# Two accumulator banks in turn for the tower, a product ring of two banks, and the first two tiles' fields copied in three groups

## The chip, the cores and the metric

The kernel runs on one core of a Trainium2 chip. The metric is the device time of one execution in microseconds. Before the change it is 874.51 us, the median of 3 runs (871.94 to 874.99).

## What is computed

For 2048 samples with 39 categorical fields, each field's embedding (16 numbers) is looked up: `x` is (batch, 39, 16). A two-layer compressed interaction network and a small dense tower follow:

```python
for W in (W0, W1):              # (128, 39*39), (128, 128*39)
    inter = (x[:, :, None, :] * x_emb[:, None, :, :]).reshape(B, last * F, D)
    x = jnp.einsum('bid,hi->bhd', inter, W)
    outs.append(x.sum(axis=-1))
h = jnp.concatenate([*outs, dense_ctx], axis=1)   # 128 + 128 + 16
h = jnp.maximum(h @ W_top1 + b_top1, 0.0)         # 272 -> 512
h = jnp.maximum(h @ W_top2 + b_top2, 0.0)         # 512 -> 256
y = h @ W_top3                                    # 256 -> 1
```

## The kernel before

**Tiling.** There are 16 tiles of 128 samples; a tile has 4 blocks of 32 samples, and a block has 512 columns (32 samples x 16 numbers). Tiles go in pairs: an iteration is a pair, with 8 periods p = 0 to 7, one for each block. Iterations 0 and 7 are written out, 1 to 6 are a loop on each engine but SP.

**Engines and queues.** Every engine has its own program in a fixed order and meets the others through semaphores only. Work of three neighbouring blocks is in flight: in period p, PE works on block p, DVE and ACT prepare block p+1, and `turn` and `correlate` finish block p-1.

**From the ids to the operands.** POOL gathers fields with large tables by indirect DMA into `emb` (L380). The first 8 fields with small tables (14 for tiles 0 and 1) are looked up instead: SP loads the ids (`load_idb`, L286), DVE makes a one-hot matrix (`compare`, L532), PE multiplies it with the table (`look_up`, L667), DVE adds the parts into `emb` (`keep_looked`, L541). SP then copies the whole tile's `emb` to `eT` in DRAM, transposed, in chunks of 64 bytes (`put_fields`, L303, two DMAs), and reads it back with 20 DMAs for two blocks at a time (`load_ops`, L316) into the five operand tiles of `ops`. The first three count as early, the last two as late.

**A block.** DVE multiplies two operands into a bank of `ring` (`multiply`, L553), ACT copies it to `hi` in reduced precision (`high`, L394), DVE subtracts the two into `lo` (`low`, L558). There are six such chunks, in the order low(c), multiply(c+2); `multiply` waits until the `low` that last read its bank is done (`lo_ready`). The third chunk is followed by squares on ACT (L401, L402) and DVE (L562). PE does three matmuls per chunk into `px` (L692 to L694, after L687 for the squares); with transposes (`turn`, L702, L707) after the third chunk. ACT copies `xT`, makes `diag` (L468, four instructions) and goes on with the fourth chunk. PE's `correlate` (L720) multiplies the two into `mid`, ACT copies that to `gram`. `second` (L738) is the second interaction layer, 39 matmuls a tile, spread over the blocks by `OUT1`.

**The tower.** It runs once a pair, into the one bank `acc`, which `second` uses too. `tower(0)` comes in PE's program between a block's last chunk and `correlate`, `tower(1)` behind `correlate`. In period p=4 of the next iteration come both halves of the first dense layer (`first_dense`, L757, L759): half 0 in `tower(0)`, half 1 in `tower(1)`; half 1 waits until ACT (`first_relu`, L454, L455) and DVE (`h1l`, L637) have emptied the bank. In p=5, `second_dense` (L768) is in `tower(0)` and `third_dense` (L775) in `tower(1)`, with ACT's relu L485 between them. ACT copies `y` in p=6. `second` for the first tile of a pair waits for `y`, for the second tile until z1 (`z1h` on ACT, `z1l` on DVE, L630) of the first has left the bank.

**The start.** SP's order is: ids and weights, the ids of (tile 0, group 0), (0, 1), (1, 0), `put_fields(0)`, `load_ops` for blocks 0 and 1, ids of (1, 1), `load_ops` for blocks 2 and 3, ids of tile 2, `w1T` (2.5 MB), `put_fields(1)`. The second look-up of tile 1 lies in periods 0 and 1 of DVE and PE.

Of the kernel before, what the change touches and what calls it, by code (L numbers as in the profile page):

```python
# [7 lines left out]
ACT = mybir.ActivationFunctionType  # L8
# [8 lines left out]
P = 128  # L17
# [24 lines left out]
RING = 3  # L42
# [8 lines left out]
TAIL = 7  # L51
HB = 2
HALVES = BLOCKS // HB
PH = PB // HB
# [7 lines left out]
L1_AT, L2_AT, L3_AT = (12, 12), 13, 13  # L62
# [65 lines left out]
def build(nc, dram, tables, out):  # L128
# [18 lines left out]
    def landed(it, n, tile):  # L147

        return count(it, 16 * (F - LOOK), 16 * (F - LOOK) * (tile // 2 + 1)) - 16 * (S - LOOK)

    with ExitStack() as ctx:
# [56 lines left out]
        acc = ps("acc", [P, COLS])  # L208
# [30 lines left out]

        eT_in = [sem(f"eT_in{n}") for n in range(2)]  # L240
# [27 lines left out]
        block = ctx.enter_context(nc.Block())  # L268

        @block.sync  # L270
        def _(sp):
# [22 lines left out]
            def put_fields(it, t):  # L294
# [7 lines left out]
                for at, m in ((0, F), (F, WRAP)):  # L302
                    sp.dma_start(eT[n, at:at + m, :].rearrange("f (b d) -> b f d", d=D), emb[:, n, 0:m, :]).then_inc(eT_in[n], 16)  # L303

            def load_ops(it, h):

                n, b = h // HALVES % 2, h % 2
                wait(sp, eT_in[n], count(it, 32, 32 * (h // HALVES // 2 + 1)))
# [64 lines left out]
        def _(pool):  # L373
            def gather(it, n):

                wait(pool, eT_in[n], count(it, 32, 0))
                wait(pool, ids_in[n], count(it, 16, 16))
                pool.sem_inc(gather_open, 1)
                for f in range(first_field(it, n), F):
# [3 lines left out]
                    ).then_inc(gathered[n], 16)  # L383
# [8 lines left out]
        def _(act):  # L392
# [29 lines left out]
            copy(wsq[P // 2:2 * F, :], raw["wsq"][P // 2:2 * F, :]).then_inc(wsq_done, 1)  # L422
            square(0, 0)
# [3 lines left out]
            def period(it, p):  # L427
# [7 lines left out]
                for n, at in enumerate(Z1_AT):  # L435
                    mlp, s = of_pair(it, p, at + 1)
                    if mlp:
                        wait(act, out1_done, count(it, PAIR, PAIR * s + n + 1))
                        copy(z1h[:, n, :], acc[:, 0:TB]).then_inc(z1_hi, 1)
                mlp, s = of_pair(it, p, L3_AT + 1)  # L440
                if mlp:
                    wait(act, l3_done, count(it, 1, s + 1))
                    wait(act, stored, count(it, 16, 16 * s))
                    copy(y[:, :], acc[0:1, 0:ROWS2]).then_inc(y_ready, 1)
# [4 lines left out]
                def first_relu(s, half):  # L449
                    wait(act, l1_done, count(it, 2, 2 * s + half + 1))  # L450
                    for a in range(2):
                        m = 2 * half + a
                        at = acc[:, a * ROWS2:(a + 1) * ROWS2]
# [425 lines left out]
```

## Time and profile before

| | |
|---|---|
| median of 3 runs | 874.51 us |
| the profiled execution | 874.48 us |
| its span, first to last instruction | 872.6 us |
| busy: PE, DVE, ACT, POOL | 704.9, 606.8, 545.0, 498.1 us |
| PE waiting for the tower's `h1l` at L768 | 39.5 us, 8 times |
| DVE waiting for operands (`ops<-eT`) | 40.0 us, 4 times |

The profile is of one execution. Times are microseconds from the start of the span; L numbers are lines of the kernel before. A timeline lists each engine's instructions in order; "[2.75 <-DVE h1l L637]" says that the engine stood idle for 2.75 us before the instruction and that this DVE instruction released it. The chain of waits follows the work that ended last backwards. On ACT and DVE an instruction's duration is longer than the distance between two starts, as neighbours overlap a little.

### The profile page before, as it was taken

What the parts mean: (1) busy time and instruction counts of PE and PEld (TensorE: products, weight loads), DVE (VectorE), ACT (ScalarE), POOL (GpSimd) and SP (SyncE); (2) the same over time, 40 slices, a digit from 0 to 9 for tenths busy, and PEclk for the clock granted to TensorE, in tenths of its full rate; (3) what the DMA queues carried; (4) which work ended last, traced back from release to release, by engine and by line L of the source; (5) the groups of instructions that cost most, each with busy time, mean ns of one, the idle gap of its engine ahead of it and who ended that gap; (6) DMA issues with size and microseconds to landing.
All of it is one profiled execution on the core that took longest, in us unless ns stands there. A gap on an engine that the chain in (4) does not pass through costs nothing.

```text
span 872.6 us, 16735 instructions
## 1 busy us (share of the span) xinstructions
PE 704.9 (81%) x5568; PEld 602.1 (69%) x5568; DVE 606.8 (70%) x1061; ACT 545.0 (62%) x1163; POOL 498.1 (57%) x488
## 2 busy tenths in 40 slices
PE   1206747999699987999799978998799969998796
PEld 1205535888588776877688867887688858887685
DVE  4409679798768876798578867787579866876510
ACT  3005557777577665777477675777577765876642
POOL 6777877777777777557773777467672740000000
PEclk9999969999899998999799999999899989998899
DMA  6195998587728785787738694879539782853000
GB/s 166 28 173 137 190 218 153 132 147 164 136 59 146 164 137 119 137 158 140 140 67 145 163 126 108 150 146 155 139 76 146 161 128 61 150 159 87 5 1 1
DMA packets 208029, 109.45 MB, mean 125 GB/s; under 512 B 175218, under 2 KB 184623, under 8 KB 207868
## 3 DMA queue, kind: packets, MB, share of 16 engines
q1 hardware_dynamic: 192508, 105.04, 58.6%
q0 software_dynamic: 15488, 4.00, 6.2%
q8 instruction: 17, 0.28, 0.1%
q14 instruction: 16, 0.13, 0.1%
HBM read 99.00 MB, written 9.97 MB: 125 GB/s over the span
## 4 chain that ended last, share of the span: by engine, by line
PE 47%; DVE 20%; ACT 12%; issue 10%; DMA 5%; POOL 3%; SPq 2%; ACTq 0%; DVEq 0%; POOLq 0%
PE acc L738 13%; PE mid L720 7%; DVE ring L553 7%; DVE lo L558 7%; PE px L692 5%; PE px L693 5%; PE px L694 5%; PE acc L768 4%; ACT hi L394 4%; DVE onehot L532 4%; POOL emb L380 3%; ACT diag L468 3%; DMA eT<-emb 3%; PE acc L757 2%; DMA ops<-eT 2%
## 5 line engine op out<-in xcount | busy, mean ns | idle before, releaser
L380 POOL DMA_INDIRECT emb<-in_tbl,idx x484 | 497.9, 1029 | 211.2 <-issue 146.8
L558 DVE TENSOR_TENSOR lo<-ring,hi 128x512 fp32r<-128x512 f32 x384 | 262.6, 684 | 170.0 <-ACT hi L394 169.6
L394 ACT ACTIVATE hi<-ring 128x512 fp32r<-128x512 f32 x384 | 229.2, 599 | 178.8 <-DVE ring L553 102.9
L553 DVE TENSOR_TENSOR ring<-ops 128x512 f32<-128x512 f32 x384 | 264.2, 688 | 40.0 <-DMA ops<-eT 40.0
L692 PE MATMUL px<-hi,w0h 128*128 128x512 f32 x384 | 160.9, 419 | 5.6 <-DVE lo L558 5.6
L738 PE MATMUL acc<-gram,w1T 128*128 128x128 f32 x1248 | 158.6, 278 | 0.8 <-DVE z1l L630 0.8
L738 PEld LDWEIGHTS acc<-gram,w1T 128*128 128x128 f32 x1248 | 149.6, 191 | 12.2 <-issue 8.7
L693 PE MATMUL px<-hi,w0l 128*128 128x512 f32 x384 | 153.6, 400 | 0.0
L694 PE MATMUL px<-lo,w0h 128*128 128x512 f32 x384 | 152.2, 396 | 0.0
L720 PE MATMUL mid<-diag,xT 64*128 64x160 f32 x1024 | 88.5, 312 | 26.6 <-DVE emb L541 14.1
L394 ACT ACTIVATE gram<-mid 128x960 f32<-128x960 f32 (+1 forms) x128 | 83.2, 707 | 27.0 <-PE mid L720 27.0
L720 PEld LDWEIGHTS mid<-diag,xT 64*128 64x128 f32 x1024 | 73.4, 190 | 37.0 <-issue 31.6
L692 PEld LDWEIGHTS px<-hi,w0h 128*128 128x128 f32 x384 | 74.5, 194 | 19.9 <-DVE lo L558 6.0
L694 PEld LDWEIGHTS px<-lo,w0h 128*128 128x128 f32 x384 | 74.1, 193 | 16.9
L693 PEld LDWEIGHTS px<-hi,w0l 128*128 128x128 f32 x384 | 74.6, 194 | 14.1
L468 ACT ACTIVATE diag<-mid,c 128x156 f32<-128x156 f32 x256 | 77.4, 384 | 0.0
L532 DVE TENSOR_SCALAR onehot<-idb,c 125x1024 bf16<-125x1024 f16 (+1 forms) x144 | 61.7, 473 | 4.0 <-DMA idb<-in_idsT 4.0
L687 PE MATMUL px<-sq,wsq 117*128 117x512 f32 x64 | 32.0, 501 | 35.9 <-DVE sq L562 35.2
L401 ACT ACTIVATE sq<-ops 117x512 fp32r<-117x512 f32 x64 | 39.9, 623 | 31.6 <-DMA ops<-eT 31.6
L768 PE MATMUL acc<-h1h,wt2h 128*128 128x256 f32 x64 | 25.5, 399 | 39.5 <-DVE h1l L637 39.5
L667 PE MATMUL mid<-tparts,onehot 125*128 125x48 bf16 x1024 | 31.2, 188 | 28.1 <-DVE tparts L573 18.2
L667 PEld LDWEIGHTS mid<-tparts,onehot 125*128 125x128 bf16 x1024 | 29.5, 99 | 29.4 <-DVE tparts L573 18.2
(67 smaller groups left out, 646.6 us busy)
## 6 DMA issues: line engine op xcount, KB each, us to landing
ops<-eT SPq DMA_DIRECT2D x480, 156.0 KB
emb<-in_tbl,idx POOLq DMA_INDIRECT x484
ops<-eT SPq DMA_DIRECT2D x160, 44.0 KB
eT<-emb SPq DMA_DIRECT2D x16, 312.0 KB, 10.7
eT<-emb SPq DMA_DIRECT2D x16, 296.0 KB, 13.6
idb<-in_idsT SPq DMA_DIRECT2D x16, 256.0 KB
w1T<-in_W1T SPq DMA_DIRECT2D x1, 2496.0 KB, 10.8
gram<-in_W_top SPq DMA_DIRECT2D x2, 512.0 KB, 9.9
```

What stands on the lines that cost most here:

```text
L380: pool.indirect_dma_start(out=emb[:, n, f, :], out_offset=None, in_=tables[f], in_offset=bass.IndirectOffsetOnAxis(ap=idx[:, n, f:f + 1], ...
L394: return act.activation(dst, src, ACT.Copy)
L468: op = act.activation(diag[:, k % 2, :, b, 0:F], src, ACT.Copy, scale=own[:, b:b + 1])
L532: op = dve.tensor_scalar(onehot[0:KT, c, 0:n], idb[0:KT, 0:n], numb[0:KT, c:c + 1], None, ALU.is_equal)
L553: dve.tensor_tensor(ring[c % RING][:, :], ops[:, b, n, columns(k)], ops[:, b, m, columns(k)], ALU.mult).then_inc(product, 1)
L558: dve.tensor_tensor(lo[:, c, :], ring[c % RING][:, :], hi[:, c, :].bitcast(F32), ALU.subtract).then_inc(lo_ready, 1)
L667: op = pe.matmul(mid[:, 2, n * D * PARTS:(n + 1) * D * PARTS], onehot[0:KT, c, n * TB:(n + 1) * TB], tparts[g][0][:, n, c, :, :].rearrange ...
L692: pe.matmul(px[:, :], w0h[:, c, :], hi[:, c, :], start=False, stop=False)
L693: pe.matmul(px[:, :], w0l[:, c, :], hi[:, c, :], start=False, stop=False)
L694: pe.matmul(px[:, :], w0h[:, c, :], lo[:, c, :], start=False, stop=(c == CH - 1)).then_inc(layer0, 1)
L720: op = pe.matmul(mid[:, bank, at * QB * J:(at + 1) * QB * J], xT[rows, g, :], diag[rows, j % 2, g, :, :], start=True, stop=True)
L738: op = pe.matmul(acc[:, 0:TB], w1T[:, j, :], gram[:, t % 2, j, :], start=(j == 0), stop=(j == F - 1))
```

## The change

- `ring` has two banks instead of three, so `multiply(c+2)` waits for the `low(c)` directly in front of it. The freed bank makes a second `acc`.
- The tower takes the two banks in turn: `second` of a pair's first tile, half 0 of the first layer and the second layer use `acc[0]`; the second tile, half 1 and the third layer `acc[1]`. Half 1 no longer waits for `h1l`, and the second tile no longer for z1. `h1l` of both halves is now in DVE's period 5 (after chunks 1 and 4), the second layer in p=5 behind `correlate`, its relu on ACT in p=6 ahead of `xT`, the third layer in p=6, the copy of `y` in p=7. `TAIL` is 8.
- For tiles 0 and 1 the fields are copied to `eT` in three groups, each when its fields are there. The ids of (1, 1) and of tile 2 are loaded ahead of the first copy, and the whole second look-up of tile 1 is done ahead of block 0's products.
- Block 0's operands are loaded alone (12 DMAs on SP, 8 on ACT), those of block 1 after them.

```diff
-RING = 3
+RING = 2
...
-TAIL = 7
+TAIL = 8
...
+GROUPED = [range(0, 14), range(14, 27), range(27, F)]
...
-L1_AT, L2_AT, L3_AT = (12, 12), 13, 13
+L1_AT, L2_AT, L3_AT = 12, 13, 14
...
-        acc = ps("acc", [P, COLS])
+        acc = [ps(f"acc{n}", [P, COLS]) for n in range(2)]
...
+        def first_ops(eng, m):
+            r = 0
+            for first, rows in zip(RUNS[m], LENGTHS):
+                eng.dma_start(ops[r:r + rows, 0, m, 0:COLS], eT[0, first:first + rows, 0:COLS]).then_inc(first_early if m < EARLY else first_late, 16)
+                r += rows
...
+                put_rows(n, range(F))
+            def put_rows(n, fields):
+                for at, a, e in ((0, fields[0], fields[-1] + 1), (F, fields[0], min(fields[-1] + 1, WRAP))):
+                    sp.dma_start(eT[n, at + a:at + e, :].rearrange("f (b d) -> b f d", d=D), emb[:, n, a:e, :]).then_inc(eT_in[n], 16)
+            def put_first(n):
+                sp.wait_ge(look_kept, lookups(0, n + 1))
+                put_rows(n, GROUPED[0])
+                sp.wait_ge(first_gathered[n], 16 * len(GROUPED[1]))
+                put_rows(n, GROUPED[1])
+                sp.wait_ge(gathered[n], landed(0, n, n))
+                put_rows(n, GROUPED[2])
...
-            put_fields(0, 0)
+            load_idb(0, 1, 1)
+            load_idb(0, 2, 0)
+            put_first(0)
             load_ids(0, 2)
-            load_ops(0, 0)
-            load_idb(0, 1, 1)
+            sp.wait_ge(eT_in[0], put(0, 1))
+            for m in (2, 1, 4):
+                first_ops(sp, m)
+            for m in (2, 0, 1, 3, 4):
+                r = 0
+                for first, rows in zip(RUNS[m], LENGTHS):
+                    sp.dma_start(ops[r:r + rows, 0, m, COLS:2 * COLS], eT[0, first:first + rows, COLS:2 * COLS]).then_inc(early_in[0] if m < EARLY else late_in[0], 16)
+                    r += rows
             load_ops(0, 1)
-            load_idb(0, 2, 0)
             sp.dma_start(w1T[:, :, :].rearrange("p j h -> p (j h)"), dram["W1T"]).then_inc(w1_in, 16)
-            put_fields(0, 1)
+            put_first(1)
...
             def square(it, k):
                 h, b, uses = half_of(k)
-                if k % HB == 0:
+                if isinstance(it, int) and it * PB + k == 0:
+                    act.wait_ge(first_early, RUNS_EARLY)
+                elif k % HB == 0 or isinstance(it, int) and it * PB + k == 1:
                     wait(act, early_in[b], count(it, RUNS_EARLY * PH // 2, RUNS_EARLY * uses))
...
             copy(wsq[P // 2:2 * F, :], raw["wsq"][P // 2:2 * F, :]).then_inc(wsq_done, 1)
+            act.wait_ge(eT_in[0], put(0, 1))
+            for m in (0, 3):
+                first_ops(act, m)
             square(0, 0)
...
-                mlp, s = of_pair(it, p, L1_AT[1] + 1)
+                mlp, s = of_pair(it, p, L1_AT + 1)
                 if mlp:
                     first_relu(s, 1)
+                mlp, s = of_pair(it, p, L2_AT + 1)
+                if mlp:
+                    wait(act, l2_done, count(it, 1, s + 1))
+                    wait(act, stored, count(it, 16, 16 * s))
+                    for m in range(N2 // P):
+                        op = act.activation(h2[:, m, :], acc[0][:, m * ROWS2:(m + 1) * ROWS2], ACT.Relu, bias=bt2[:, m:m + 1])
+                    op.then_inc(h2_ready, 1)
...
-                mlp, s = of_pair(it, p, L1_AT[0])
+                mlp, s = of_pair(it, p, L1_AT)
                 if mlp:
                     first_relu(s, 0)
-                mlp, s = of_pair(it, p, L2_AT)
-                if mlp:
-                    wait(act, l2_done, count(it, 1, s + 1))
-                    for m in range(N2 // P):
-                        op = act.activation(h2[:, m, :], acc[:, m * ROWS2:(m + 1) * ROWS2], ACT.Relu, bias=bt2[:, m:m + 1])
-                    op.then_inc(h2_ready, 1)
...
-            compare(0, 1, 0, range(C))
-            keep_looked(0, 1, 0)
+            for g in range(len(SPANS)):
+                compare(0, 1, g, range(C))
+                keep_looked(0, 1, g)
...
-                        mlp, s = of_pair(it, p, L1_AT[half] + half)
-                        if mlp and c == (5, 3)[half]:
+                        mlp, s = of_pair(it, p, L1_AT + 1)
+                        if mlp and c == (1, 4)[half]:
                             wait(dve, h1_hi, count(it, 2, 2 * s + half + 1))
                             m = slice(2 * half, 2 * half + 2)
-                            dve.tensor_tensor(h1l[:, m, :], acc[:, :].rearrange("p (m b) -> p m b", b=ROWS2),
+                            dve.tensor_tensor(h1l[:, m, :], acc[half][:, :].rearrange("p (m b) -> p m b", b=ROWS2),
                                               h1h[:, m, :].bitcast(F32), ALU.subtract).then_inc(h1_lo, 1)
...
-                        if t % 2 == 0:
-                            wait(pe, y_ready, count(it, 1, t // 2))
-                        else:
-                            wait(pe, z1_lo, count(it, PAIR, t))
+                        wait(pe, (h2_ready, y_ready)[t % 2], count(it, 1, t // 2))
                     for j in range(j0, j1):
-                        op = pe.matmul(acc[:, 0:TB], w1T[:, j, :], gram[:, t % 2, j, :], start=(j == 0), stop=(j == F - 1))
+                        op = pe.matmul(acc[t % 2][:, 0:TB], w1T[:, j, :], gram[:, t % 2, j, :], start=(j == 0), stop=(j == F - 1))
                     if j1 == F:
                         op.then_inc(out1_done, 1)
...
-                    else:
-                        wait(pe, h1_lo, count(it, 2, 2 * s + 1))
                     for a in range(2):
                         w = slice((2 * half + a) * P, (2 * half + a + 1) * P)
-                        o = acc[:, a * ROWS2:(a + 1) * ROWS2]
+                        o = acc[half][:, a * ROWS2:(a + 1) * ROWS2]
...
-                    now, s = of_pair(it, p, L1_AT[place])
+                    now, s = of_pair(it, p, L1_AT)
                     if now:
                         first_dense(s, place)
                     now, s = of_pair(it, p, L2_AT)
-                    if now and place == 0:
+                    if now and place == 1:
                         second_dense(s)
                     now, s = of_pair(it, p, L3_AT)
                     if now and place == 1:
...
-                if isinstance(it, int) and it == 0 and p == 1:
-                    look_up(0, 1, 1)
```

## Rows read from the trace of the kernel before

**Rows 1.** The page: TensorE's granted clock in 40 slices, tenths of full speed.

```profile
PEclk9999969999899998999799999999899989998899
```

**Rows 2.** The list of waits: us in total, times, longest us.

```profile
DVE ring L553 <- DMA ops<-eT: 40.0, 4, 25.0
...
PE acc L768 <- DVE h1l L637: 39.5, 8, 5.6
```

**Rows 3.** PE's timeline, 404 to 489: start us, us, instruction, idle before it.

```profile
404.11 0.48 PE L687 MATMUL px<-sq,wsq 117*128 117x512 f32 x1
...
409.55 0.28 PE L757 MATMUL acc<-o0h,wt1h 128*128 128x256 f32 x1
...
411.32 1.36 PE L720 MATMUL mid<-diag,xT 64*128 64x160 f32 x16
415.43 0.39 PE L757 MATMUL acc<-o0h,wt1h 128*128 128x256 f32 x1 [2.75 <-DVE h1l L637]
...
448.45 0.48 PE L687 MATMUL px<-sq,wsq 117*128 117x512 f32 x1
...
458.20 0.48 PE L687 MATMUL px<-sq,wsq 117*128 117x512 f32 x1
...
488.02 1.36 PE L720 MATMUL mid<-diag,xT 64*128 64x160 f32 x16 [1.53 <-DVE emb L541]
```

**Rows 4.** The chain of waits, 427 to 437: start us, us, what.

```profile
429.53 4.96 PE acc L768 x24
434.49 1.29 PE mid L720 x16
435.78 0.95 PE acc L775 x4
```

**Rows 5.** DVE's timeline, 469 to 495, columns as in group 3.

```profile
469.80 0.69 DVE L558 TENSOR_TENSOR lo<-ring,hi 128x512 fp32r<-128x512 f32 x1 [0.91 <-ACT hi L394]
...
487.33 0.55 DVE L541 TENSOR_REDUCE emb<-mid 128x128 f32<-128x384 f32 x1
...
492.75 0.69 DVE L558 TENSOR_TENSOR lo<-ring,hi 128x512 fp32r<-128x512 f32 x1 [2.47 <-ACT hi L394]
493.35 0.69 DVE L553 TENSOR_TENSOR ring<-ops 128x512 f32<-128x512 f32 x1
494.07 0.49 DVE L625 TENSOR_TENSOR denseT<-dense,denseT 16x256 fp32r<-16x256 f32 x1
```

**Rows 6.** ACT's timeline, 421 to 427.

```profile
421.62 0.60 ACT L394 ACTIVATE hi<-ring 128x512 fp32r<-128x512 f32 x1 [0.44 <-DVE ring L553]
...
426.15 0.61 ACT L394 ACTIVATE hi<-ring 128x512 fp32r<-128x512 f32 x1
```

**Rows 7.** DVE's timeline, 28 to 113.

```profile
28.09 3.48 DVE L532 TENSOR_SCALAR onehot<-idb,c 125x1024 bf16<-125x1024 f16 x8
...
65.33 0.70 DVE L553 TENSOR_TENSOR ring<-ops 128x512 f32<-128x512 f32 x1 [3.02 <-DMA ops<-eT]
...
112.68 0.70 DVE L553 TENSOR_TENSOR ring<-ops 128x512 f32<-128x512 f32 x1 [10.01 <-DMA ops<-eT]
```

**Rows 8.** The chain of waits, 0 to 110, columns as in group 4.

```profile
41.22 8.38 DMA eT<-emb
...
86.27 16.12 DMA eT<-emb
```

**Rows 9.** SP's queue (timeline), 83 to 84.

```profile
83.49 0.43 SPq L342 DMA_DIRECT2D w1T<-in_W1T  x1
```

**Rows 10.** The chain of waits at the end, 846 to 862.

```profile
846.56 0.29 ACT z1h L394
...
847.31 8.96 PE acc L738 x78
...
858.81 0.13 PE acc L759
...
861.29 0.98 PE acc L757 x6
```

More of the change, by code:

```diff
@@ L147, in landed, with put @@
     def landed(it, n, tile):
-        return count(it, 16 * (F - LOOK), 16 * (F - LOOK) * (tile // 2 + 1)) - 16 * (S - LOOK)
+        return count(it, 16 * (F - LOOK), 16 * (F - LOOK) * (tile // 2)) + 16 * len(GROUPED[2])
+    def put(it, tiles):
+        return count(it, 32, 32 * tiles) + 32 * (len(GROUPED) - 1)
     with ExitStack() as ctx:
@@ L238, in build @@
         mlp_high, mlp_low, dense_hi, dense_lo = sem("mlp_high"), sem("mlp_low"), sem("dense_hi"), sem("dense_lo")
+        first_gathered = [sem(f"first_gathered{n}") for n in range(2)]
+        first_early, first_late = sem("first_early"), sem("first_late")
         eT_in = [sem(f"eT_in{n}") for n in range(2)]
@@ L374, in gather @@
             def gather(it, n):
-                wait(pool, eT_in[n], count(it, 32, 0))
+                wait(pool, eT_in[n], put(it, 0) if not isinstance(it, int) else 0)
                 wait(pool, ids_in[n], count(it, 16, 16))
@@ L438, in period @@
                         wait(act, out1_done, count(it, PAIR, PAIR * s + n + 1))
-                        copy(z1h[:, n, :], acc[:, 0:TB]).then_inc(z1_hi, 1)
+                        copy(z1h[:, n, :], acc[n][:, 0:TB]).then_inc(z1_hi, 1)
                 mlp, s = of_pair(it, p, L3_AT + 1)
@@ L442, in period @@
                     wait(act, l3_done, count(it, 1, s + 1))
-                    wait(act, stored, count(it, 16, 16 * s))
-                    copy(y[:, :], acc[0:1, 0:ROWS2]).then_inc(y_ready, 1)
+                    copy(y[:, :], acc[1][0:1, 0:ROWS2]).then_inc(y_ready, 1)
                 if more:
@@ L452, in first_relu @@
                         m = 2 * half + a
-                        at = acc[:, a * ROWS2:(a + 1) * ROWS2]
+                        at = acc[half][:, a * ROWS2:(a + 1) * ROWS2]
                         act.activation(h1h[:, m, :], at, ACT.Relu, bias=bt1[:, m:m + 1])
@@ L539, in keep_looked @@
                 wait(dve, looked, lookups(it, t) + g + 1)
-                wait(dve, eT_in[t % 2], count(it, 32, 32 * (t // 2)))
+                if not isinstance(it, int) or it * PAIR + t >= PAIR:
+                    wait(dve, eT_in[t % 2], put(it, t // 2))
                 dve.tensor_reduce(emb[:, t % 2, span[0]:span[-1] + 1, :].rearrange("p f d -> p (f d)"),
@@ L547, in multiply @@
                 h, b, uses = half_of(k)
-                if k % HB == 0 and c == 0:
+                block_0, block_1 = (isinstance(it, int) and it * PB + k == one for one in range(2))
+                if c == 0 and block_0:
+                    dve.wait_ge(first_early, RUNS_EARLY)
+                elif c == 0 and (k % HB == 0 or block_1):
                     wait(dve, early_in[b], count(it, RUNS_EARLY * PH // 2, RUNS_EARLY * uses))
-                if k % HB == 0 and n == EARLY and m == 0:
+                if n == EARLY and m == 0 and block_0:
+                    dve.wait_ge(first_late, RUNS_LATE)
+                elif n == EARLY and m == 0 and (k % HB == 0 or block_1):
                     wait(dve, late_in[b], count(it, RUNS_LATE * PH // 2, RUNS_LATE * uses))
@@ L610, in period @@
                         make(it, k, c, after)
-                    if isinstance(it, int) and it == 0 and p == 0 and c >= 2:
-                        compare(0, 1, 1, range(2 * c - 4, 2 * c - 2))
-                    if isinstance(it, int) and it == 0 and p == 1 and c == 1:
-                        keep_looked(0, 1, 1)
                     hot_, t = ahead(it, p, 1)
@@ L669, in look_up @@
                 op.then_inc(looked, 1)
-            for t, g in ((0, 0), (0, 1), (1, 0)):
+            for t, g in ((0, 0), (0, 1), (1, 0), (1, 1)):
                 if t == 0:
@@ L767, in second_dense @@
                             for n, (wt, x) in enumerate(((wt2h, h1h), (wt2l, h1h), (wt2h, h1l))):
-                                op = pe.matmul(acc[:, m * ROWS2:(m + 1) * ROWS2], wt[:, c, w], x[:, c, :],
+                                op = pe.matmul(acc[0][:, m * ROWS2:(m + 1) * ROWS2], wt[:, c, w], x[:, c, :],
                                                start=(c + n == 0), stop=(c == N1 // P - 1 and n == 2))
@@ L774, in third_dense @@
                     for c in range(N2 // P):
-                        op = pe.matmul(acc[0:1, 0:ROWS2], wt3[:, c:c + 1], h2[:, c, :], start=(c == 0), stop=(c == N2 // P - 1))
+                        op = pe.matmul(acc[1][0:1, 0:ROWS2], wt3[:, c:c + 1], h2[:, c, :], start=(c == 0), stop=(c == N2 // P - 1))
                     op.then_inc(l3_done, 1)
```

10 lines of the change are left out of this document (3 added, 7 removed).

## The prediction, made before the result was known

> **What bounds the kernel now.** I read the page's busy lines and clock first, then the list of waits, then PE's timeline over one iteration (eight blocks, one pair of tiles), and last the chain of waits at the start and the end.
>
> The page shows TensorE's granted clock at full speed nearly everywhere [rows 1]. In the middle PE's queue sets the pace. A plain block, whose tower work is `second` (L738), takes 448.45 to 458.20 = 9.75 us [rows 3] and PE has no gap in it. The list of waits shows where PE stands still [rows 2]: L768 for `h1l`, 39.5 us in 8 times; the timeline adds L720, which waits 1.53 us for the looked-up rows (`emb`) at 488.02 [rows 3], once in each iteration with a look-up at p=2. The same iteration shows the tower in full: block p=4 starts at 404.11; the first half of the first dense layer runs 409.55 to 411.32; the second half waits for `h1l` until 415.43 because both use the one bank `acc` [rows 3]; the second layer waits until 429.53 and runs 4.96 us, 0.21 us a matmul where the first layer's 14 took 1.77, 0.13 each (the clock was at its lower level of 1.2 GHz after the idle time), and the third follows [rows 3, 4]; p=7 starts at 448.45. So p=4 to p=6 take 44.3 us.
>
> The start is set by transfers: DVE waits 40.0 us in 4 times for `ops` [rows 2], the last of the large ones for tile 1's first block, 10.01 us until 112.68 [rows 7]. In the chain of waits its cause is the copy of tile 1's fields to `eT`, 86.27 to 102.39 [rows 8]; it was issued behind the 2.5 MB of `w1T` [rows 9]. At the end there is only the tower's own chain [rows 10].
>
> **The change, part by part.** The profiled run took 874.48 us for a span of 872.6, 1.9 us around it, and the median is 874.51: I sum against the span and add 1.9.
>
> **Ring of two.** A product (L553) now writes the bank that the subtraction (L558) just in front of it on DVE has read, and waits for its semaphore; with three banks the wait was for the one before that, always past. No row of before shows a DVE instruction waiting for its immediate predecessor. The bounds: 492.75 to 493.35 is the normal start-to-start, 0.60 us, which is 0.09 less than the duration, so successors overlap. 494.07 starts 0.72 after 493.35, that is after its full 0.69 [rows 5]. The lower bound is 0 (it can't gain: nothing is removed), the upper 0.23: the 0.09 of overlap plus the 0.14 that PE needs from the end of `emb` at 487.88 to its start at 488.02, the longest handover in these rows [rows 3, 5]. I take 0.12, by the row that starts after its predecessor's end. All 384 products would be 46 us, but most lie under PE's 9.75: DVE's six pairs and square cost 7.8 us of a block, and it idles 0.91 before `low` at 469.80 [rows 5] and about as much before the fourth `low`, so 6 x 0.12 disappear there.
> The Trainium skill, "VectorE: DVE Perf Modes", section "The DRAIN you can't avoid", says that a semaphore after each DVE op costs nothing extra, as the next op waits for the pipe to empty anyway; its next section says that an op that is not held starts earlier. The rows agree with the second (0.60 against 0.69). By the first the ring would be free and the sum 842.
>
> It is not hidden where DVE has no gap: from 469.80 to `emb` at 487.33 (blocks p=1 and p=2, with the compares of L532) DVE is without idle time but for 0.65 us that ACT sets. Eight products lie in front of `emb`, L720 waits for `emb` already [rows 3, 5], so this adds 8 x 0.12 = 0.95 us per iteration, six iterations (the seventh has no look-up): **+5.7**. In the first iteration, whose blocks have no `second` to hide it, about three products a block over four blocks and the look-up: **+2**.
>
> **Two banks for the tower.** Walk with S4 = 404.11. The second half (1.77 on PE) no longer waits for `h1l`: S5 = 5.44 + 1.77 + 1.29 (L720) + 1.77 = S4 + 10.26, no low clock there (before: 13.5). What is late next? In p=5 ACT does the second half's relus between the third copy and the fourth: from copy 421.62 to 426.15 is 4.53 us with four relus [rows 6], the same insertion as now. DVE starts `low` 2.07 after S5 (1.85, and 0.2 for ACT's end of the gram copy), product 0.72, ACT's third copy 0.80 later, + 4.53, + 0.65: fourth `low` at S5 + 8.8. From there to the end of the second `h1l`, now at c=4: `low` 0.60, product 0.72, two compares 0.79, `low` 0.60, product 0.72, two compares 0.79, `h1l` 0.68 = 4.9. So the second layer starts at S5 + 13.7 = 428.06, only 1.5 us before today's 429.53: **the stall moves from the bank to DVE's and ACT's order**. PE idles 2.9 us before L720 and 4.1 after it, so I charge the 4.96 of the low clock again [rows 4]. S6 = 433.05.
> In p=6 ACT's two `h2` relus (0.75) come in front of xT and diag: fourth copy at S6 + 7.25, `low` + 7.9, product, `emb` done, L720 at S6 + 9.9; then 1.29, `second` 1.58 and the third layer, moved here, 0.95. S7 = S6 + 13.7 = 446.75 against 448.45: **1.7 us less** per iteration. `second` of the next tile waits for `h2` (S6 + 5.7) and needs it at S6 + 8.5: covered. Six times: **-10.2**. The last iteration has neither compares nor look-up in its way: the same walk gives S7 3.7 earlier: **-3.7**. The `y` copy moves one block on, 0.36 us on an idle ACT: nothing.
> End: tile 15's `second` has its own bank and doesn't wait for z1l (0.8 from the end of its twin), and the second half starts at 858.94 and not at 861.29 [rows 10]: its relus and its `h1l` then come 2.4 earlier: **-3.2** in all. One more period in the tail holds no work.
>
> **The start.** SP's order is now: load ids for (1,1), ids for tile 2, then the groups. The first waits for the compare that ends at 31.57 [rows 7]; the transfer took up to 3.9 us; the eight 768-wide compares are three quarters of 3.48 = 2.6, so groups 0 and 1 are issued at 38.3, not at 27. The gathers of group 2 land at 40.8, under the copy, so the copy of 8.4 us [rows 8] runs 39.5 to 48 with the ids' load beside it, against 49.60: 1.6 earlier. Then block 0 alone: half the bytes on two queues. Today all of `ops` is there at 65.33, 15.7 after `eT` [rows 7, 8]; half, with some 2 us of latency, 9: late part at 57, 8 us earlier. The other half keeps its pace and meets block 1. But tile 1's `eT` decides: SP is through with the second load at 69.5, issues w1T and the groups at once (look-ups are done, the gathers land at 72.6), behind ops bytes that flow until 75. w1T and the copy took 83.49 to 102.39 = 18.9; without latency 17: `eT` at 91.5, 10.9 earlier. `ops` follows 10.3 after it as today (102.39 to 112.68), at 101.8, while DVE is through with what it has at about 92.6: the wait stays near 9 us and only starts earlier. Block 4 starts **10.9 earlier**. The next gate is tile 2, whose copy is bound by POOL's gathers (1.25 us each, no earlier than today): its operands came 7 us before their need at block 8, and now come some 5 before it. The compares moved before block 0 cost nothing there, as DVE waited 25 us for `ops` [rows 2].
>
> Sum: -10.9 + 2 - 10.2 - 3.7 + 5.7 - 3.2 = -20.3: span 852.3, time **854.2**.
>
> **The rivals.**
> A. The ring is free (0 per product). For: a wait by the same queue could be met within the overlap. Against: 494.07. Then -5.7, -2 and 0.6 x 7 in the tower's walk fall off: 842.
> B. The start gives less: if the six smaller copies, the ids' load and w1T share the transfers worse than the two did, `eT` of tile 1 is there at 97, and 5 us are left: 860. For: the copy of 16.1 us beside w1T took twice the 8.4 of the one alone [rows 8].
> C. The clock: if p=2's longer wait (2.5 us) drops it as the 2.75 at 415.43 did, L720 and a block follow at the lower level, some 2 us in six iterations: 866. If instead the shorter stall of p=5 leaves it up, 2.1 less in seven: 840.
> D. Slower: DVE becomes the bound. One product costs x; at x the loss is about 95x (13 products on the path per iteration, and the first one) against 32 us of gains, so it decides from x = 0.34, where 6x also eats the 1.8 us of a plain block's idle. At x = 0.4: +38 - 32 + 22 (35 plain blocks x 0.63) = 902. Against: no handover in the rows is over 0.14, x over 0.23.
> E. No change: the tower's new order is late on ACT and DVE by as much as it wins (h1l a compare later each time), B and x = 0.2 together: 871.
>
> **How the numbers follow.** Forecast 0.46, A 0.19, B 0.12, C low clock 0.07, C high clock 0.05, D 0.06, E 0.05. The range 838 to 866 takes in A, B and both of C with x from 0 to 0.23 (862) and leaves out D and E. A measurement of this kernel tells 0.5% (4.4 us) from no change; below 870.1 is faster: 0.89; same 0.05; slower 0.06.
>
> **What would show it.** In the changed profile: products start 0.72 after their `low` (A: 0.60); no L757 waits for `h1l`; L768 waits about 4 us after L720; L720 at the look-up of p=2 waits 2.5 us, not 1.5; a plain block still 9.75; p=4 to p=6 together 42.6; DVE's waits for `ops` sum to about 28; first product at 54, block 4's at 102. I am wrong if plain blocks grow over 9.8 or block 4 isn't earlier than 107.

## The result, and the profile after

The changed kernel takes **854.6 us** in the median of 4 runs (853.9 to 855.5), the kernel before 874.3 beside it: a ratio of 0.978, 95% interval 0.976 to 0.980. The forecast was 854.2. The profiled run took 855.5 us for a span of 853.6, so the two spans differ by 19.0 us where 20.3 were forecast.

The page of the kernel after: span, TensorE's granted clock (against [rows 1]), and the groups of the subtraction (L605, before L558) and the product (L600, before L553).

```profile
span 853.6 us, 16758 instructions
...
PEclk9998789999799997999899998999899998999799
...
L605 DVE TENSOR_TENSOR lo<-ring,hi 128x512 fp32r<-128x512 f32 x384 | 263.1, 685 | 111.7 <-ACT hi L430 111.2
L600 DVE TENSOR_TENSOR ring<-ops 128x512 f32<-128x512 f32 x384 | 269.6, 702 | 44.7 <-DMA ops<-eT 26.9
```

The list of waits of the kernel after, against [rows 2]. L808 was L768, L764 was L720, L711 (the look-up) was L667.

```profile
PE mid L764 <- ACT diag L515: 34.7, 11, 5.6
...
DVE ring L600 <- DMA ops<-eT: 26.9, 4, 17.2
...
PE acc L808 <- DVE h1l L681: 25.8, 8, 4.1
...
PE mid L764 <- DVE emb L583: 23.3, 14, 3.1
PE mid L711 <- DVE onehot L573: 19.7, 11, 5.3
```

The waits for `ops` and for `h1l` fell, and the first dense layer (L797) no longer waits for `h1l`; before, its second half (L757) did so in 8 places, 21.9 us in all. What is left of it is 0.8 us at the end, once, for `z1l`, as before. Those for `diag`, `emb` and `onehot` rose from 12.6, 14.1 and 15.0 us. The change trades stalls at the bank and at the start for stalls on ACT's and DVE's order.

PE's timeline of the kernel after, 397 to 440 (p=4 to p=6 of one iteration), against [rows 3, 4].

```profile
397.35 0.48 PE L731 MATMUL px<-sq,wsq 117*128 117x512 f32 x1
...
404.57 1.36 PE L764 MATMUL mid<-diag,xT 64*128 64x160 f32 x16
405.86 0.39 PE L797 MATMUL acc<-o0h,wt1h 128*128 128x256 f32 x1
...
407.63 0.40 PE L731 MATMUL px<-sq,wsq 117*128 117x512 f32 x1
...
416.20 1.36 PE L764 MATMUL mid<-diag,xT 64*128 64x160 f32 x16 [3.04 <-ACT diag L515]
421.56 0.58 PE L808 MATMUL acc<-h1h,wt2h 128*128 128x256 f32 x1 [4.00 <-DVE h1l L681]
...
426.09 0.40 PE L731 MATMUL px<-sq,wsq 117*128 117x512 f32 x1
...
435.88 1.36 PE L764 MATMUL mid<-diag,xT 64*128 64x160 f32 x16 [1.26 <-DVE emb L583]
...
439.88 0.50 PE L731 MATMUL px<-sq,wsq 117*128 117x512 f32 x1
```

p=4 is 10.28 us long (forecast 10.26) with no wait at L797, p=5 ends 28.74 after S4 (28.94), p=6 42.53 after it (42.6). L808 waits 4.00 us and then needs 4.53, as its first 15 matmuls follow each other at 0.21 us, the lower clock.

Every block begins with L731 (L687 before), so the differences between its starts give the block lengths. Worked out so for each iteration:

```
             first block  iteration 0: p0..p7                             block 8   it. 1-6  last, to its p7
before             69.16   8.62 11.72 14.01 21.01  8.85  9.80 14.91 9.76   167.84    580.53   83.34
after              63.67   9.55 13.16 14.14 15.37  9.17 10.91 15.27 9.76   161.00    575.69   78.34
ring_only          72.13   9.21 13.08 14.65 20.58  9.16 11.60 14.58 10.05  175.04    593.87   83.94
start_only         65.97   8.45 14.63 12.18 17.62  9.15 10.95 13.76 9.75   162.46    578.84   80.43
tower_only         70.11   9.21 13.27 14.25 19.61  9.16 10.58 15.58 10.02  171.79    575.57   79.43
w1_late            66.38   9.54 10.00 14.60  9.05 10.65 11.74 14.66 10.00  156.62    574.64   78.58

one iteration (no.)  p0    p1    p2    p3    p4     p5     p6     p7    mean of 1-6: p4    p5     p6
before (4)          9.75  9.75 13.19  9.78 14.30  17.98  11.79  9.76               14.05  18.70  11.79
after (4)           9.76  9.74 14.28  9.77 10.28  18.34  13.79  9.78               10.28  18.52  13.80
ring_only (1)       9.77  9.75 14.28  9.79 13.94  19.49  12.05  9.75               14.30  19.34  12.05
h1l_c2 (3)          9.75  9.75 14.30  9.77 10.27  12.75  16.10  9.80               10.27  13.26  15.32
between (1)         9.75  9.75 13.14 10.08 10.30  18.29  13.47  9.78               10.30  17.91  13.25
relu_late (5)       9.75  9.74 14.27  9.75 10.28  12.03  17.37  9.78               10.28  12.31  16.66
three (1)           9.75  9.74 13.15 10.07 10.28  14.25  13.14  9.78               10.29  13.96  13.26
```

The kernel before has its shortest p=5 in the iteration shown (17.98 of 17.98 to 19.03), so p=4 to p=6 are better compared by the means: p=4 fell by 3.8, p=5 by 0.2, and p=6 rose by 2.0.

So the 19.0 us are: 6.8 up to block 8 (forecast 8.9), 4.8 in iterations 1 to 6 (4.5), 5.0 in the last one (3.7), and 2.3 behind it (3.2).

### The profile page after: what moved, and what is told of

Its sections match the earlier page's. It is cut to its first block, busy times and chain, and to the rows that moved or that the text cites. A ratio compares the mean times of both kernels' runs of the same rounds, so it can differ in the third digit from the quotient of the medians.

```text
span 853.6 us, 16758 instructions
## 1 busy us (share of the span) xinstructions
PE 701.3 (82%) x5568; PEld 599.1 (70%) x5568; DVE 641.9 (75%) x1061; ACT 541.6 (63%) x1163; POOL 498.5 (58%) x488
## 4 chain that ended last, share of the span: by engine, by line
PE 43%; DVE 21%; ACT 14%; issue 10%; SPq 5%; POOL 3%; DMA 3%; ACTq 0%; DVEq 0%; POOLq 0%
PE acc L780 13%; DVE lo L605 9%; PE mid L764 6%; PE px L736 5%; DVE ring L600 5%; PE acc L808 5%; PE px L737 4%; PE px L738 4%; ACT hi L430 4%; DVE onehot L573 4%; POOL emb L416 3%; ACT diag L515 3%; SPq L323 2%; SPq L345 2%; ACT sq L439 2%
## 5 line engine op out<-in xcount | busy, mean ns | idle before, releaser
L605 DVE TENSOR_TENSOR lo<-ring,hi 128x512 fp32r<-128x512 f32 x384 | 263.1, 685 | 111.7 <-ACT hi L430 111.2
L600 DVE TENSOR_TENSOR ring<-ops 128x512 f32<-128x512 f32 x384 | 269.6, 702 | 44.7 <-DMA ops<-eT 26.9
L780 PE MATMUL acc<-gram,w1T 128*128 128x128 f32 x1248 | 158.5, 278 | 0.2 <-ACT h L506 0.2
L780 PEld LDWEIGHTS acc<-gram,w1T 128*128 128x128 f32 x1248 | 149.4, 191 | 11.8 <-issue 8.3
L764 PE MATMUL mid<-diag,xT 64*128 64x160 f32 x1024 | 93.9, 326 | 57.9 <-ACT diag L515 34.7
L764 PEld LDWEIGHTS mid<-diag,xT 64*128 64x128 f32 x1024 | 78.1, 199 | 69.6 <-issue 64.9
L737 PEld LDWEIGHTS px<-hi,w0l 128*128 128x128 f32 x384 | 74.2, 193 | 14.2
L736 PEld LDWEIGHTS px<-hi,w0h 128*128 128x128 f32 x384 | 74.2, 193 | 14.1
L711 PE MATMUL mid<-tparts,onehot 125*128 125x48 bf16 x1024 | 30.5, 187 | 30.9 <-DVE tparts L620 17.9
L731 PE MATMUL px<-sq,wsq 117*128 117x512 f32 x64 | 31.6, 493 | 27.2 <-DVE sq L609 24.2
L711 PEld LDWEIGHTS mid<-tparts,onehot 125*128 125x128 bf16 x1024 | 28.8, 98 | 32.2 <-DVE tparts L620 17.9
L808 PE MATMUL acc<-h1h,wt2h 128*128 128x256 f32 x64 | 25.8, 403 | 25.8 <-DVE h1l L681 25.8
```

Source lines behind the costliest of these rows:

```text
L600: dve.tensor_tensor(ring[c % RING][:, :], ops[:, b, n, columns(k)], ops[:, b, m, columns(k)], ALU.mult).then_inc(product, 1)
L605: dve.tensor_tensor(lo[:, c, :], ring[c % RING][:, :], hi[:, c, :].bitcast(F32), ALU.subtract).then_inc(lo_ready, 1)
L736: pe.matmul(px[:, :], w0h[:, c, :], hi[:, c, :], start=False, stop=False)
L737: pe.matmul(px[:, :], w0l[:, c, :], hi[:, c, :], start=False, stop=False)
L764: op = pe.matmul(mid[:, bank, at * QB * J:(at + 1) * QB * J], xT[rows, g, :], diag[rows, j % 2, g, :, :], start=True, stop=True)
L780: op = pe.matmul(acc[t % 2][:, 0:TB], w1T[:, j, :], gram[:, t % 2, j, :], start=(j == 0), stop=(j == F - 1))
```

## The experiments

Each kernel ran beside the kernel before on the same chip; ratios are against that. A distance in us between two changed kernels compares medians of different chips (the kernel before took 874.3 to 876.9 beside them), and a few us of it can be noise.

**The ring alone.** The kernel before with one line changed.

```diff
-RING = 3
+RING = 2
```

> The kernel before with a ring of two banks and nothing else; the tower keeps its one bank and its places. Theory 1 (a product starts 0.72 instead of 0.60 after its subtraction, and only what has no idle time in front of it counts): about 1.1 us more at the look-up of p=2 in six iterations, some 0.9 in p=4 to p=6 of seven (three or four products on the way to each h1l, two to emb) and 2 in the first blocks: 6.6 + 6.5 + 2 = 15 us slower, about 889. Theory 2 (every product's 0.12 is paid): 384 x 0.12 = 46 us slower, 920. Theory 3 (the ring's price is hidden by PE nearly everywhere, the longer wait at p=2 has another cause): within 4 us of before.

Measured 896.1 us, ratio 1.022 (1.019 to 1.025), 20 us slower: the ring is not free, and it cost more than the 15 us expected. DVE's timeline of this kernel where it has no gap ahead of the look-up (p=2):

```profile
490.05 0.70 DVE L553 TENSOR_TENSOR ring<-ops 128x512 f32<-128x512 f32 x1
490.65 0.88 DVE L532 TENSOR_SCALAR onehot<-idb,c 125x1024 bf16<-125x1024 f16 x2
491.45 0.68 DVE L558 TENSOR_TENSOR lo<-ring,hi 128x512 fp32r<-128x512 f32 x1
492.17 0.70 DVE L553 TENSOR_TENSOR ring<-ops 128x512 f32<-128x512 f32 x1
```

The product starts 0.72 us after its subtraction (491.45 to 492.17), the next instruction 0.60 after the product. The Trainium skill, "VectorE: DVE Perf Modes", "The DRAIN you can't avoid", has a semaphore between two ops cost nothing extra; where the wait is for the instruction directly in front, these rows disagree by 0.12 us. The price of 384 products would be 46 us; the blocks show where it comes through: in each iteration p=2 grows by 1.1 and p=4 to p=6 by 1.1 together, 13.3 us in iterations 1 to 6, and 4.2 in the first iteration, where 2 were expected. The last iteration and the end add 2.1. The plain blocks stay at 9.75, as the walk said. The first block was 3.0 later too; that place moves by up to 3 us between profiles of the same start (below).

**The start alone**, with three ring banks and the tower of before: `GROUPED`, `put_first`, `first_ops` and the early look-up from the diff, and

```diff
 RING = 3
```

> The kernel before with the start of the changed one (three copy groups, block 0's operands alone on two queues, tile 1's second look-up first), with three ring banks and the old tower. Theory 1 (the start's gain is the earlier copy of tile 1's fields and survives to the end): block 4's first product waits until about 103, the late part until 109, 8.6 us earlier than before, and all of it is kept as the ring's 2 us of the first blocks fall off: 866. Rival (tile 2's gathers on POOL, which are not earlier, take it back at block 8): under 4 us, 871 or more.

Measured 867.0, ratio 0.991 (0.988 to 0.994), close to the 866 expected, but not all of it lies where the theory had it. Block 8 starts at 162.5 and not at 167.8, which is 5.4 of the 8.5 us between the two spans. Another 1.7 lie in iterations 1 to 6 and 2.9 in the last one, and the end takes 1.5 back. The three edits of the start (copy groups, block 0's operands alone, the early look-up) were not run one by one, so which of them brings how much is not shown.

**Ring and tower alone**, with the start of before.

```diff
-RING = 3
+RING = 2
...
-L1_AT, L2_AT, L3_AT = (12, 12), 13, 13
+L1_AT, L2_AT, L3_AT = 12, 13, 14
...
-        acc = ps("acc", [P, COLS])
+        acc = [ps(f"acc{n}", [P, COLS]) for n in range(2)]
...
```

> The kernel before with ring of two and the tower in two banks, and the old start. Theory 1 (the parts add up): 854.6 + 8.6 = 863. By my walk: steady iterations 4.8 less, the last 5.0 less, the end 2.3 less, the ring's price in the first blocks 2 more: 874.3 - 10.1 = 864. Rival (parts overlap: a later start hides the ring's price in the first blocks): 861.

Measured 865.9, ratio 0.990 (0.987 to 0.994). Start and tower give 0.9 and 1.0%, the whole change 2.2% (2.0 to 2.5): within their intervals they add up. Since the ring alone costs 2.2%, the two tower banks in themselves are worth some 3.2%: two thirds of what they bring is paid to the ring.

**Where the second `h1l` stands.** The prediction has the stall of p=5 move "to DVE's and ACT's order". In the kernel after the second `h1l` comes after the fifth chunk's work, two subtractions behind the fourth copy, which ACT makes late. One number puts it ahead of them:

```diff
-                        if mlp and c == (1, 4)[half]:
+                        if mlp and c == (1, 2)[half]:
```

> The changed kernel with the second h1l after chunk 2 of DVE's period 5 instead of chunk 4. Theory 1 (in the changed kernel L808 waits 4.0 us after L764 only because h1l stands behind two pairs and two compares on DVE, while its data are there at 414.4, in DVE's idle 0.66 us before the fourth subtraction): L808 starts directly after L764, 4.0 us earlier in six iterations and less in the last: 25.8 us of wait go, and about 829. If the shorter idle time also keeps the clock at its upper level through L808, 2.1 us more in seven iterations: 815. Rival (another wait takes its place: ACT's relu of half 1 comes no earlier, or the fourth subtraction is late by 0.6 and holds emb and lo in p=6): half of it, 842.

Measured 831.8, ratio 0.949 (0.946 to 0.952): 23 us below the kernel after, more than the whole change brought, and near the 829 of the first theory. PE's timeline of this kernel, 410 to 432:

```profile
410.88 1.36 PE L764 MATMUL mid<-diag,xT 64*128 64x160 f32 x16 [2.94 <-ACT diag L515]
412.17 0.39 PE L808 MATMUL acc<-h1h,wt2h 128*128 128x256 f32 x1
...
415.15 0.39 PE L731 MATMUL px<-sq,wsq 117*128 117x512 f32 x1
...
425.65 1.88 PE L764 MATMUL mid<-diag,xT 64*128 64x160 f32 x16 [2.01 <-DVE emb L583]
427.46 2.91 PE L780 MATMUL acc<-gram,w1T 128*128 128x128 f32 x14
```

L808 follows L764 at once and takes 2.98 instead of 4.53: p=5 falls from 18.3 to 12.7, 4.0 of wait and 1.5 of clock. But in four iterations of six p=6 gives 2.3 back: L764 waits 2.01 for `emb`, and it and L780 behind it run at the lower clock (2.91 against 1.83 for 14). In the other two L808 runs at the lower clock, p=5 is 14.2, and p=6 stays at 13.8. Stretches of this kernel (engine columns: busy us and instructions; then the granted clock, the DMA share, GB/s):

```profile
410.00:414.00 4.00, 3.12 (x31) 2.98 (x32) 3.91 (x8) 3.47 (x8) 2.97 (x4) 1.00 0.91 191
424.00:428.00 4.00, 2.35 (x18) 2.05 (x19) 3.83 (x7) 1.58 (x4) 2.83 (x3) 0.79 0.07 6
```

**Something between subtraction and product.** In the kernel after, with DVE's other work of a chunk (compares, squares, `emb`, `z1l`, `h1l`, `o0l`) put between `low(c)` and `multiply(c + 2)`:

```diff
             def make(it, k, c, more):
-                low(it, k, c)
                 if c + 2 < CH:
...
                     if more:
-                        if c == 3:
+                        low(it, k, c)
+                        if c == 2:
                             square_low(it, k)
-                        make(it, k, c, after)
...
+                    if more:
+                        make(it, k, c, after)
```

> The changed kernel with DVE's other work of a chunk (compares, emb, z1l, h1l, o0l, and the square's subtraction with chunk 2) between the chunk's subtraction and its product instead of behind both. Same instructions. Theory 1 (the 0.12 us is the product's wait for the instruction directly in front of it, and goes where another stands between): such products start 0.60 after their neighbour, five in p=1 and two in p=2; with emb one product earlier, p=2 falls from 14.3 by 1.2, p=6 by 0.7, p=5 by 0.8: 2.7 in six iterations and about 1 in the last, some 837. Theory 2 (the 0.12 is a price of writing the bank that was just read, whatever stands between): only emb and h1l one product earlier, 1.3 to 1.8 per iteration: 845. Theory 3 (what DVE saves, ACT's chain of the third copy, squares and diag takes): 850.

Measured 844.3, ratio 0.963 (0.959 to 0.968), 10 us below the kernel after. Its DVE timeline:

```profile
439.82 0.68 DVE L605 TENSOR_TENSOR lo<-ring,hi 128x512 fp32r<-128x512 f32 x1
440.42 0.67 DVE L609 TENSOR_TENSOR sq<-sqt,sq 39x512 fp32r<-39x512 f32 x1
441.02 0.68 DVE L600 TENSOR_TENSOR ring<-ops 128x512 f32<-128x512 f32 x1
442.43 0.69 DVE L605 TENSOR_TENSOR lo<-ring,hi 128x512 fp32r<-128x512 f32 x1 [0.72 <-ACT hi L430]
443.15 0.70 DVE L600 TENSOR_TENSOR ring<-ops 128x512 f32<-128x512 f32 x1
```

With the squares between, subtraction, square and product follow each other at 0.60 us; directly behind its subtraction the product again takes 0.72. Work and banks are the same and another neighbour stands between, so the rows show the price to be one of the immediate wait. By the time alone it would look otherwise: 844.3 is the 845 of the second theory, in which the price stays and only `emb` and `h1l` come one product earlier. That part is in the measured gain too, and no run separates the two. p=2 falls from 14.3 to 13.14, but p=3 pays 0.3 of it: p=2 and p=3 together take 23.2 us, against 24.1 in the kernel after and 22.95 with three banks. Of the tower, p=5 and p=6 give 0.6 each on average: 2.0 us an iteration in all. The gain is smaller than the 837 of the first theory.

**`w1T` behind the operands.** The kernel after, with its 2.5 MB load moved from ahead of tile 1's fields to behind tile 1's operands.

```diff
             load_ops(0, 1)
-            sp.dma_start(w1T[:, :, :].rearrange("p j h -> p (j h)"), dram["W1T"]).then_inc(w1_in, 16)
             put_first(1)
...
                     load_ops(it, k // HB)
+                if isinstance(it, int) and it == 0 and p == 1:
+                    sp.dma_start(w1T[:, :, :].rearrange("p j h -> p (j h)"), dram["W1T"]).then_inc(w1_in, 16)
```

> The changed kernel with the 2.5 MB load of w1T issued after the operands of tile 1's first two blocks instead of ahead of tile 1's field copy. Theory 1 (the copy, which lands at 93.6, is held by w1T's bytes): it lands some 6 us earlier, the waits of 4.7 and 2.7 us before block 4's products go, block 4 starts 5 to 7 us earlier; if POOL's gathers of tile 2 don't take it back, 848 to 850. Rival (the 12 us that the third part of the copy's issue takes are the copy's own chunks of 64 bytes and the landing of the gathers): under 2 us, 853; or the gain is lost at block 8 to tile 2, 854.

Measured 848.2, ratio 0.968 (0.964 to 0.972), 6 us below the kernel after. SP's queue in the kernel after, then in this one:

```profile
70.65 0.37 SPq L378 DMA_DIRECT2D w1T<-in_W1T  x1
71.07 19.12 SPq L323 DMA_DIRECT2D eT<-emb  x6
...
93.62 6.36 SPq L345 DMA_DIRECT2D ops<-eT  x16
```

```profile
72.13 11.86 SPq L323 DMA_DIRECT2D eT<-emb  x6
...
87.26 7.98 SPq L345 DMA_DIRECT2D ops<-eT  x20
95.29 0.36 SPq L387 DMA_DIRECT2D w1T<-in_W1T  x1
```

Without `w1T` beside it SP is through with the groups in 11.9 and not 19.1 us. Block p=3 of the first iteration falls from 15.4 to 9.05, and the two blocks behind it take 2.3 of the 6.3 back. p=1 falls by 3.2 too (in the kernel after DVE waits 2.40 us for `ops` at 79.85, here it doesn't), while the first block starts 2.7 later. In all block 8 starts 4.4 us earlier.

**ACT's relus behind `diag`.** On top of the earlier `h1l`, the second half's relus moved from ahead of the `xT` and `diag` copies to behind them.

```diff
-                mlp, s = of_pair(it, p, L1_AT + 1)
-                if mlp:
-                    first_relu(s, 1)
...
                     op.then_inc(diag_ready, 1)
+                mlp, s = of_pair(it, p, L1_AT + 1)
+                if mlp:
+                    first_relu(s, 1)
```

> As h1l_c2, and ACT's relus of half 1 stand behind diag instead of ahead of xT. Theory (in p=5 PE waits 2.9 us at L764 for diag, of which the four relus' 1.43 are the cause, and then h1l is the next to be late by 0.6): L808 starts 0.8 earlier in seven iterations, about 826. Rival (h1l, now 1 us later on DVE, pushes the fourth subtraction and with it lo and emb of p=6 back by as much): 831.

A miss: 835.9, ratio 0.956 (0.951 to 0.961), where 826 was expected. The kernel without the edit has 0.949 (0.946 to 0.952): the intervals touch and the two profiled spans are 831.5 and 830.7, so the edit brings nothing, and that it costs 4 us is not shown. In iterations 1 to 6 the trace is 5.5 us longer than without it, in the last one 4.0 shorter. p=5 fell by 0.7 as forecast, but p=6 rose from 16.1 to 17.4 and p=2 in two iterations from 14.3 to 15.6. PE's timeline of this kernel, the p=6 behind a short p=5:

```profile
423.74 2.51 PE L764 MATMUL mid<-diag,xT 64*128 64x160 f32 x16 [2.40 <-DVE emb L583]
426.18 2.26 PE L780 MATMUL acc<-gram,w1T 128*128 128x128 f32 x14
```

L764 waits 2.40 us for `emb` and then runs at the lower clock, 2.51 and not 1.36. I had costed the edit on ACT and left out DVE: what p=5 saves, PE waits for `emb` in p=6.

**The edits together.** `all_four` has the four edits above (no diff of its own), `three` leaves the relus where the kernel after has them, and `three_h2` is `three` with the two `h2` relus moved behind `diag` in p=6:

```diff
-                mlp, s = of_pair(it, p, L2_AT + 1)
-                if mlp:
...
                     op.then_inc(diag_ready, 1)
+                mlp, s = of_pair(it, p, L2_AT + 1)
+                if mlp:
...
```

> The changed kernel with all four edits: the second h1l after chunk 2, the relus behind diag, DVE's other work between subtraction and product, and w1T late. If the gains add: 832 - 5 (relu_late) - 6 x 1.9 (p=2 and p=6 of between; its part in p=5 is gone with h1l's wait) - 5 (w1_late) = 810. If they overlap at PE's own length (a plain block 9.75, PE's work of an iteration 82.5) it can't be below about 800.

> The kernel after with three edits: the second h1l one place earlier, the added DVE work between the low part and the product, and the w1T load behind the first block loads of period 1. ScalarE's order is that of the kernel after. With all four edits (the relus of half 1 behind the diagonal copies as the fourth) the median was 811.5 us. The fourth edit alone, on top of the earlier h1l, gave 835.9 us against 831.8 without it. If what it gave back there (a lower TensorE clock and a wait for emb in the block behind, 2.1 us of block against 0.7 saved) is there beside the other two edits too, this kernel is the fastest of all, about 807 to 809 us; if the fourth edit's 0.7 us per iteration holds once the other two have moved emb, this one takes 811.5 + 7 * 0.7 = about 816 us.

> The kernel before this one in the list, and in addition ScalarE's two relus into h2 stand behind the diagonal copies. The blocks p6 then have the diagonals 0.8 us earlier (two relus of about 0.4 us each), and with them the copies that the subtractions wait for. If the block is set by that chain, 7 iterations * 0.8 = 5 us less than the kernel before this one in the list; if it is set by emb on DVE and by the lower clock there, no change within 1.5 us.

Measured 811.5 (0.927, 0.922 to 0.931), 810.4 (0.925, 0.922 to 0.928) and 809.3 (0.924, 0.921 to 0.927): no difference between them that a run can tell. So both moves on ACT are worth nothing here. In `all_four` p=5 is 12.0 to 12.1 in five iterations of six and p=6 mostly 14.9 or 16.5; in `three` p=5 is 12.7 to 15.5 and p=6 13.1 to 13.6. In `three_h2` p=6 is 13.1 to 13.6 as well: what L767 no longer waits there (0.6 to 1.1 us for `emb` in `three`), L783 waits (0.3 to 0.7) for the relus that now come later, so that block is not set by `diag`. The 810 expected for `all_four` counted 5 us for its relus, which these runs don't show; the number came out by luck in that term. All three beat the kernel after by some 44 us and the kernel before by 65.

## Why the prediction held, and which of its steps did not

- **The ring at 0.12 us: held.** 0.72 in the rows of the ring alone, and 0.60 in `between` where something stands in the middle. Rival A (free, 842) fell with 896.1 for the ring alone. D asked for 0.34 or more and fell too. (By the prediction's own 95 us per us of price, the 0.23 of its upper bound gives about 865, not 862; the range holds it either way.)
- **Eight products ahead of the look-up, +0.95: the size was 1.11, the place partly wrong.** The prediction had L764's wait grow from 1.53 to 2.5. PE's timeline of the kernel after, p=2:

```profile
377.63 1.78 PE L711 MATMUL mid<-tparts,onehot 125*128 125x48 bf16 x64 [1.08 <-DVE onehot L573]
...
384.71 1.36 PE L764 MATMUL mid<-diag,xT 64*128 64x160 f32 x16 [1.79 <-DVE emb L583]
```

  In the trace of before L667 waits 0.15 at that place and L720 1.53. The delay is met first at the look-up, which waits for the compares that stand behind the same products (+0.93), and only 0.26 of it is new at L764. I walked DVE to `emb` and left out the earlier reader. The count was short too: the trace of before has ten products between 469.80 and 487.33, not eight.
- **p=4 to p=6, 1.7 less: 1.95 on average.** S5, S6 and S7 came within 0.2 us of the walk; the mean of the six differs a little because the iterations vary, before from 44.1 to 45.2 and after from 42.3 to 43.2. L808's 24 matmuls take 4.5 to 5.5 in them, before's L768 4.4 to 5.5. The stall did move from the bank to DVE's and ACT's order, and `h1l_c2` shows it: one position on DVE takes the 4.00 us away.
- **The last iteration, -3.7: -5.0.** Its p=4 to p=6 gave 3.8. The other 1.2 is p=3, 10.96 before and 9.74 after, which no step of the prediction had. ACT's timeline of the kernel before shows what sets it:

```profile
780.07 0.42 ACT L394 ACTIVATE denseT<-dense 80x256 fp32r<-80x256 f32 x1 [2.12 <-DMA dense<-in_denseT]
```

  SP issues the load of `dense` behind tile 15's operands, and these wait for the copy of tile 15's fields. ACT, held by the load, makes `diag` late, and L720 waits 1.14 us for it. The kernel after has no such wait (the time from the issue of the copy to the operands' issue is 13.1 us there, 14.7 before), `start_only` has one of 0.80 that PE does not feel (9.75), `tower_only` one of 1.97 (11.25), `ring_only` one of 2.71 (12.0). So 1.2 of the 5.0 us came with the transfers and not with the tower.
- **The start, -10.9 + 2: -6.8.** The step that failed is the pace of tile 1's fields beside `w1T`, taken at 17 us of transfer: SP's groups ended at 90.2 (71.07 + 19.12), and the operands were issued at 93.62, 8.8 earlier than before and not 10.9. DVE's timeline of the kernel after, against [rows 7]:

```profile
57.13 1.30 DVE L600 TENSOR_TENSOR ring<-ops 128x512 f32<-128x512 f32 x2 [17.18 <-DMA ops<-eT]
...
103.23 0.70 DVE L600 TENSOR_TENSOR ring<-ops 128x512 f32<-128x512 f32 x1 [4.69 <-DMA ops<-eT]
```

  The first product came at 57.13 (forecast 54), block 4's at 103.23 (102), and up to block 8 the ring cost 2.6 where 2 was forecast (9.45 earlier in, 6.84 out). The first product also came 9.2 us after the fields of tile 0 were in `eT` (47.93), where 6 were forecast and 10.35 passed before; block 4 did not feel it, as it found 4.69 us of wait instead of the 9 forecast. Rival B's mechanism, six copies and `w1T` sharing the transfers worse, is thus in part what happened, and `w1_late` shows its price. The place is also less steady than one profile tells: `start_only`, `h1l_c2`, `between` and `relu_late` have this same start and block 8 at 162.5 to 163.7, against 161.0; the two kernels with a ring of two and the start of before have it at 171.8 and 175.0. By these the start alone is worth 5.4 us with a ring of three (167.8 to 162.5) and 8 to 14 with a ring of two (171.8 or 175.0 to between 161.0 and 163.7); its size is not settled better than that.
- **The end, -3.2: -2.3.** The chain of waits of the kernel after:

```profile
844.55 0.70 DVE h1l L681
845.26 0.04 issue
845.30 4.48 PE acc L808 x24
```

  The 24 matmuls took 3.15 in the trace of before, at the full clock, and I carried that over; here the first 14 follow each other at 0.21 us, the lower clock. The wait ahead of them is 2.36 us in both.
- **The clock in the middle: as forecast, but not tested at p=2.** C asked for p=2's wait to reach 2.5 us and drop the clock; the wait came to 1.79, so its condition never arose, and L764 at 384.71 runs at full speed. (In `h1l_c2` and `relu_late` waits of 2.0 and 2.4 us for `emb` in p=6 did have matmuls at the lower clock behind them.) L808 in p=5 ran at the lower clock, as charged, in 4.53 and not 4.96.
- **The total came nearer than its terms, by luck:** start 2.1 short, end 0.9 short, last iteration 1.3 over, iterations 0.3 over (the look-up 1.0 dearer than forecast, the tower 1.5 better, the other blocks 0.2 worse).

What stays open: what decides whether, and how soon, the clock falls at the stall ahead of L764 in p=5.

## What to carry to other kernels

A buffer taken from a ring isn't free where it makes an instruction wait for the one in front of it on its engine: put independent work between the two, and the price goes. When a bank or buffer is doubled to remove a wait, walk to the next late thing and cost its place at once; here one position in DVE's order was worth more than the whole change. A delay on an engine has to be charged at the first reader on its path, and an edit that closes a gap at one place has to be followed to the end of the next two blocks, where the gap may come back with a lower clock.

## What the runs showed that was not expected

The same wait can leave TensorE at either clock, and the fall can come at once or later. PE's timeline of `three`, the same place in three iterations:

```profile
307.17 1.36 PE L767 MATMUL mid<-diag,xT 64*128 64x160 f32 x16 [2.94 <-ACT diag L516]
...
396.23 1.36 PE L767 MATMUL mid<-diag,xT 64*128 64x160 f32 x16 [2.91 <-ACT diag L516]
...
487.19 2.51 PE L767 MATMUL mid<-diag,xT 64*128 64x160 f32 x16 [2.94 <-ACT diag L516]
```

The 24 matmuls of L811 that follow took 2.98 us the first time, at the full clock. The second time they took 4.47: L767 still ran at the full clock, and 17 of the 24 at the lower one, 0.21 us each. The third time both ran at the lower clock, 2.51 and 4.58. The blocks are 12.75, 14.21 and 15.50 us long. So the length of the last wait alone does not foretell it, and neither did it at the end, where 2.36 us were followed by 3.15 before and 4.48 after. By these rows one such stall costs anything from 0 to 2.8 us of clock, and a forecast should carry that as a bound. The gain of the kernels that beat this one is not in fewer waits alone: with `three_h2` the page shows a granted clock of at least nine tenths in all 40 slices (0.987 on average in the profiled run, against 0.950 in that of the kernel after), though in it, too, single stalls are followed by the lower clock.

```profile
PEclk9999999999999999999999999999999999999999
```
